# Convolution read from the PSUM bank without a padded tile, and low halves of the x and z weights made by VectorE

### What does this kernel compute?

```python
x = x + _L0_attn_ref(_layernorm(x), ...)      # a state-space mixer; the change is in here
x = x + _L0_xattn_ref(_layernorm(x), ctx_1024, ...)
x = x + _L0_ffn_ref(_layernorm(x), ...)

# the mixer's head; H=32 heads of P=64, G=8 groups of S=32, D_SSM=2048, K=4
zxbcdt = (hidden_states @ W_in + b_in) * mup_vector
z, xBC, dt = ...                              # 2048 | 2048 + 256 + 256 | 32 columns
conv = lax.conv_general_dilated(xBC_t, conv_w[:, None, :], (1,), [(K - 1, 0)], feature_group_count=CONV_DIM)
xBC = silu(conv + conv_b)                     # causal, depthwise, 4 taps along the tokens
x, Bm, Cm = ...
```

### What was edited?

The convolution reads the chunk's PSUM bank itself: ScalarE writes the last tap with the folded bias straight into `conv` (four buffers instead of two), VectorE adds the other three taps from the bank and corrects the first three columns of each batch element with one small addition (`edges`). The scaled taps and biases are made once by GpSimd in seven small operations. The projection uses six PSUM banks instead of four, the `cb` products two instead of four. VectorE makes the low halves of x2 to x15 and z2 to z15, ScalarE all high halves.

```diff
--- before.py
+++ after.py
@@ -30,7 +30,8 @@
 GJ = GC // P
 HEADS = NG * NH
 TAPS = 4
-PADT = T + TAPS - 1
+NCONV = 4
+PROJ_BANKS = (4, 5, 6, 7, 0, 1)
 NBC = 4
 NCH = 1 + NBC + 4 * NG
 NPAR = 8
@@ -132,8 +133,8 @@
 HI_ENGINE = {u: "act" for u in STREAM}
 LO_ENGINE = {u: "pool" for u in STREAM}
 for _u in STREAM:
-    if _u[0] == "z" and _u[1] % 2 and _u[1] >= 2 * GJ:
-        HI_ENGINE[_u] = LO_ENGINE[_u] = "dve"
+    if _u[0] in ("x", "z") and _u[1] >= GJ:
+        LO_ENGINE[_u] = "dve"
     if _u[0] == "down" or _u[0] == "out" and _u[1] >= 4 or _u in (("k", 0), ("v", 0)):
         LO_ENGINE[_u] = "dve"
     if _u[0] in ("gate", "up") and _u[1] >= FFN_DVE:
@@ -241,8 +242,11 @@
                                             ("u", "e", "w1", "inverse", "lnw", "rest", "da", "dt"))
     da_hi = ms("da_hi", [T, NB, HEADS], F32R)
     da_lo = ms("da_lo", [T, NB, HEADS], F32R)
-    pad = ms("pad", [P, 2, NB, PADT])
-    conv = ms("conv", [P, 2, NB, T])
+    taps = ms("taps", [P, NCH, TAPS])
+    tap_bias = ms("tap_bias", [P, NCH, TAPS])
+    base = ms("base", [P, NCH])
+    edge = ms("edge", [P, NCH, TAPS - 1])
+    conv = ms("conv", [P, NCONV, NB, T])
     bc_silu = ms("bc_silu", [P, NBC, TOK])
     cb = ms("cb", [T, 4, NB * 2, T])
     with ExitStack() as start_ctx:
@@ -325,7 +329,7 @@
     v_done, v_hi_done, v_lo_done = sem("v_done"), sem("v_hi_done"), sem("v_lo_done")
     zeros_made = sem("zeros_made")
     const_dve, const_pool, rate_done = sem("const_dve"), sem("const_pool"), sem("rate_done")
-    x_biased = sem("x_biased")
+    x_biased, taps_made = sem("x_biased"), sem("taps_made")
     proj_done, drained, silu_done = sem("proj_done"), sem("drained"), sem("silu_done")
     conv_done = [sem(f"conv_done{i}") for i in range(2)]
     u_turned, u_out, soft, soft_exp, inverse_done, dt_step = (sem(n) for n in ("u_turned", "u_out", "soft", "soft_exp", "inverse_done", "dt_step"))
@@ -399,6 +403,17 @@
         return w_lo[:, place(unit), a:b]
 
 
+    def proj_bank(c):
+        return banks[PROJ_BANKS[c % len(PROJ_BANKS)]]
+
+    def wait_read(eng, c):
+
+        if c in CONVS:
+            v = CONVS.index(c)
+            eng.wait_ge(conv_done[v % 2], TAPS * (v // 2 + 1))
+        else:
+            eng.wait_ge(drained, c + 1)
+
     def ln_bank(m):
         return banks[((4, 5), (6, 7), (7, 6))[m // NB][m % NB]][:, 0:KD * T].rearrange("p (k t) -> p k t", k=KD)
 
@@ -438,6 +453,7 @@
         eng.wait_ge(scale_dve, NSPREAD // 2)
 
 
+    TAPS_STEPS = 7
     GAP_STEPS = 4
     TAIL = 4 * (NPAIR - 1)
     SHARED = [1, NSLOT - 2, NSLOT - 1]
@@ -554,11 +570,11 @@
                     pe.wait_ge(v_lo_done, 3)
                 if c == 3:
                     pe.wait_ge(k_lo_done, 3)
-                if c >= 4:
-                    pe.wait_ge(drained, c - 3)
+                if c >= len(PROJ_BANKS):
+                    wait_read(pe, c - len(PROJ_BANKS))
                 for k in range(KD):
                     w = slice(k * P, (k + 1) * P)
-                    ins = matmul_split(pe, banks[4 + c % 4][:, 0:TOK], hi(unit)[:, w], lo(unit)[:, w], xt_hi[:, k, :], xt_lo[:, k, :],
+                    ins = matmul_split(pe, proj_bank(c)[:, 0:TOK], hi(unit)[:, w], lo(unit)[:, w], xt_hi[:, k, :], xt_lo[:, k, :],
                                        k == 0, k == KD - 1)
                 ins.then_inc(proj_done, 1)
 
@@ -594,10 +610,12 @@
                     pe.wait_ge(silu_done, NBC)
                     pe.wait_ge(u_out, 1)
                     pe.wait_ge(k_lo_done, 4)
+                    if g >= 3:
+                        pe.wait_ge(cb_out, g - 2)
                     rows = slice((g - 1) * ST, g * ST)
                     for n in range(NB * 2):
                         b, q = n // 2, n % 2
-                        ins = pe.matmul(banks[g - 1][0:T, n * T:(n + 1) * T], bc_silu[rows, q, tok(b)], bc_silu[rows, 2 + q, tok(b)],
+                        ins = pe.matmul(banks[2 + (g - 1) % 2][0:T, n * T:(n + 1) * T], bc_silu[rows, q, tok(b)], bc_silu[rows, 2 + q, tok(b)],
                                         start=True, stop=True)
                     ins.then_inc(cb_done, 1)
 
@@ -669,6 +687,8 @@
             pe.wait_ge(cb_out, 4)
             segments(0)
             pe.wait_ge(drained, NCH)
+            for i in range(2):
+                pe.wait_ge(conv_done[i], TAPS * len(CONVS) // 2)
             for s in range(NG + 1):
                 if 0 < s < NG:
                     segments(s)
@@ -948,7 +968,7 @@
 
             def drain(c):
                 act.wait_ge(proj_done, c + 1)
-                bank, (kind, n) = banks[4 + c % 4], CHUNKS[c]
+                bank, (kind, n) = proj_bank(c), CHUNKS[c]
                 if kind == "dt":
                     act.activation(u_heads[:], bank[0:HEADS, 0:TOK], ACT.Identity, bias=bias[0:HEADS, 0:1],
                                    scale=par[0:HEADS, 0, MUP_:MUP_ + 1]).then_inc(drained, 1)
@@ -957,18 +977,18 @@
                                    scale=par[:, c, MUP_:MUP_ + 1]).then_inc(drained, 1)
                 else:
                     v = CONVS.index(c)
-                    if v >= 2:
-                        act.wait_ge(conv_done[v % 2], TAPS * (v // 2))
-                    act.activation(pad[:, v % 2, :, TAPS - 1:], bank[:, 0:TOK].rearrange("p (b t) -> p b t", b=NB), ACT.Identity,
-                                   bias=bias[:, c:c + 1], scale=par[:, c, MUP_:MUP_ + 1]).then_inc(drained, 1)
+                    if v >= NCONV:
+                        act.wait_ge(silu_done, v - NCONV + 1)
+                    act.activation(conv[:, v % NCONV].rearrange("p b t -> p (b t)"), bank[:, 0:TOK], ACT.Identity,
+                                   bias=base[:, c:c + 1], scale=taps[:, c, TAPS - 1:TAPS]).then_inc(drained, 1)
 
             def silu_of(v):
                 act.wait_ge(conv_done[v % 2], TAPS * (v // 2 + 1))
                 to = bc_silu[:, v, :] if v < NBC else xs[:, v - NBC, :]
-                act.activation(to, conv[:, v % 2].rearrange("p b t -> p (b t)"), ACT.Silu).then_inc(silu_done, 1)
+                act.activation(to, conv[:, v % NCONV].rearrange("p b t -> p (b t)"), ACT.Silu).then_inc(silu_done, 1)
 
             drain(0)
-            act.wait_ge(const_pool, 1)
+            act.wait_ge(taps_made, TAPS_STEPS)
             split_hi("bc", 0, 1)
             drain(1)
             act.wait_ge(u_turned, 1)
@@ -995,7 +1015,7 @@
                 for j in range(4):
                     c = 1 + NBC + 4 * g + j
                     drain(c)
-                    while v < len(CONVS) and CONVS[v] <= c - 2:
+                    while v < len(CONVS) and CONVS[v] <= c - 3:
                         silu_of(v)
                         v += 1
                     if g < NG - 1:
@@ -1173,9 +1193,6 @@
                     pool.tensor_tensor(lo(unit), raw(unit), hi(unit).bitcast(F32), ALU.subtract).then_inc(lo_done["pool"], 1)
 
             pool.memset(zeros[:], 0.0).then_inc(zeros_made, 1)
-            for i in range(2):
-                ins = pool.memset(pad[:, i, :, 0:TAPS - 1], 0.0)
-            ins.then_inc(const_pool, 1)
             pool.memset(eps[:], EPS).then_inc(const_pool, 1)
             pool.dma_start(ident[:], d["ident"]).then_inc(ident_in, 16)
             pool.dma_start(par[:], d["par"]).then_inc(par_in, 16)
@@ -1186,6 +1203,24 @@
             pool.dma_start(below_raw[:], d["below"]).then_inc(tok_in, 16)
             pool.dma_start(mask_raw[:].rearrange("t (b s) -> t b s", b=NB), d["mask"].to_broadcast([T, NB, S])).then_inc(mask_in, 16)
             split_lo("start")
+
+            made = [0]
+
+            def made_link(ins):
+                made[0] += 1
+                ins.then_inc(taps_made, 1)
+                pool.wait_ge(taps_made, made[0])
+
+
+            pool.wait_ge(par_in, 32)
+            made_link(pool.tensor_tensor(taps[:], par[:, :, TAP_:TAP_ + TAPS], par[:, :, MUP_:MUP_ + 1].to_broadcast([P, NCH, TAPS]), ALU.mult))
+            made_link(pool.tensor_tensor(tap_bias[:], taps[:], par[:, :, BIAS_:BIAS_ + 1].to_broadcast([P, NCH, TAPS]), ALU.mult))
+            made_link(pool.tensor_scalar(edge[:, :, 2], tap_bias[:, :, 0], -1.0, None, ALU.mult))
+            made_link(pool.tensor_tensor(edge[:, :, 1], edge[:, :, 2], tap_bias[:, :, 1], ALU.subtract))
+            made_link(pool.tensor_tensor(edge[:, :, 0], edge[:, :, 1], tap_bias[:, :, 2], ALU.subtract))
+            made_link(pool.tensor_tensor(base[:], tap_bias[:, :, 3], edge[:, :, 0], ALU.subtract))
+            made_link(pool.tensor_tensor(base[:], base[:], par[:, :, CONVB_], ALU.add))
+            assert made[0] == TAPS_STEPS
             split_lo("bc")
             split_lo(("in", 0))
 
@@ -1374,30 +1409,38 @@
 
 
             def tap(v, k):
-                c = CONVS[v]
-                out, padded = conv[:, v % 2], pad[:, v % 2]
-                if k == 0:
+
+                c, back = CONVS[v], TAPS - 1 - k
+                of, to = proj_bank(c)[:, 0:TOK].rearrange("p (b t) -> p b t", b=NB), conv[:, v % NCONV]
```

(30 more changed lines are left out.)

### Where does the old version spend its time?

The page is one execution under the profiler, slowest core; times in us unless marked ns, Lnnn a source line. Parts: engine busy times, 40 slices in busy tenths (PEclk is TensorE's granted clock), DMA queues, the critical chain, the costliest instruction groups (busy, mean ns, idle before and its releaser), DMA issues.

```text
span 461.4 us, 8177 instructions; the slowest of 8 cores (453.7 to 461.4 us)
## 1 busy us (share of the span) xinstructions
PE 416.0 (90%) x2880; PEld 381.9 (83%) x2880; DVE 326.9 (71%) x699; ACT 243.3 (53%) x593; POOL 173.3 (38%) x170
## 2 busy tenths in 40 slices
PE   6596997967788696999999999999999999999996
PEld 6596887866776585889999999988999999999994
DVE  1669999898778786685554545565698777766762
ACT  2465635447334343545865666663565555555540
POOL 4256695627724534335673665772000000000000
PEclk8789797989659887999999999999999999999999
DMA  8923423520041202214031332230166666575401
GB/s 194 286 93 117 147 83 136 191 82 3 14 192 68 68 1 68 70 69 138 13 127 69 96 113 70 70 138 6 64 210 203 216 202 196 158 248 183 169 0 40
DMA packets 11207, 53.21 MB, mean 115 GB/s; under 512 B 1552, under 2 KB 2112, under 8 KB 11168
## 3 DMA queue, kind: packets, MB, share of 16 engines
q1 hardware_dynamic: 10288, 51.28, 33.4%
q0 software_dynamic: 336, 0.65, 0.8%
q10 hardware_dynamic: 544, 0.77, 0.6%
HBM read 52.24 MB, written 0.46 MB: 114 GB/s over the span
## 4 chain that ended last, share of the span: by engine, by line
PE 63%; DVE 22%; issue 5%; ACT 5%; DMA 3%; SPq 1%; ACTq 0%; DVEq 0%
PE bank L178 18%; PE bank L179 18%; PE bank L180 18%; DVE conv L1387 5%; DMA w_raw<-in_w_dram 3%; PE bank L646 2%; PE bank L747 2%; DVE conv L1383 2%; DVE steps_lo L1415 2%; PE bank L638 2%; DVE part L1469 1%; DVE rstd L1471 1%; DVE w_lo L1294 1%; ACT square L1026 1%; ACT w_hi L888 1%
## 5 line engine op out<-in xcount | busy, mean ns | idle before, releaser
L178 PE MATMUL bank<-xt,w_hi 128*128 128x224 f32 x476 | 135.2, 284 | 13.8 <-ACT pad L962 11.1
L1173 POOL TENSOR_TENSOR w_lo<-w_raw,w_hi 128x512 fp32r<-128x512 f32 x83 | 108.5, 1326 | 93.8 <-ACT w_hi L888 93.7
L179 PE MATMUL bank<-xt,w_hi 128*128 128x224 f32 x476 | 134.0, 281 | 0.0
L180 PE MATMUL bank<-xt,w_lo 128*128 128x224 f32 x476 | 133.3, 280 | 0.0
L888 ACT ACTIVATE w_hi<-w_raw 128x512 fp32r<-128x512 f32 x186 | 107.5, 624 | 6.5 <-DMA w_raw<-in_w_dram 6.4
L178 PEld LDWEIGHTS bank<-xt,w_hi 128*128 128x128 f32 x476 | 94.3, 198 | 18.7 <-issue 14.8
L179 PEld LDWEIGHTS bank<-xt,w_hi 128*128 128x128 f32 x476 | 94.3, 198 | 1.6
L180 PEld LDWEIGHTS bank<-xt,w_lo 128*128 128x128 f32 x476 | 94.4, 198 | 0.0
L1294 DVE TENSOR_TENSOR w_lo<-w_raw,w_hi 128x512 fp32r<-128x512 f32 x109 | 71.9, 707 | 6.1 <-ACT w_hi L888 6.0
L1387 DVE SCALAR_TENSOR_TENSOR conv<-pad,par,conv 128x224 f32<-128x224 f32 x60 | 40.6, 715 | 0.7
L1142 ACT ACTIVATE silu<-bank 128x224 f32<-128x224 f32 x33 | 11.8, 357 | 53.1 <-PE bank L180 53.1
(11 more groups left out here) (204 smaller groups left out, 897.4 us busy)
## 6 DMA issues: line engine op xcount, KB each, us to landing
w_raw<-in_w_dram SPq DMA_DIRECT2D x63, 768.0 KB, 4.4
w_raw<-in_w_dram SPq DMA_DIRECT2D x3, 256.0 KB, 6.5
c_raw<-in_ctx_t_dram ACTq DMA_DIRECT2D x2, 376.0 KB, 8.2
x<-in_x_dram SPq DMA_DIRECT2D x2, 224.0 KB, 11.5
out_dram<-x SPq DMA_DIRECT2D x2, 224.0 KB, 2.4
b_out<-in_b_out_dram POOLq DMA_DIRECT2D x1, 224.0 KB, 8.5
par<-in_par_dram POOLq DMA_DIRECT2D x1, 148.0 KB, 8.3
mask_raw<-in_mask_dram POOLq DMA_DIRECT2D x1, 82.0 KB, 12.2
```

Of the source, the lines that this page charges most:

```text
L178: pe.matmul(out, w_hi, x_hi, start=start, stop=False)
L179: pe.matmul(out, w_hi, x_lo, start=False, stop=False)
L180: return pe.matmul(out, w_lo, x_hi, start=False, stop=stop)
L1173: pool.tensor_tensor(lo(unit), raw(unit), hi(unit).bitcast(F32), ALU.subtract).then_inc(lo_done["pool"], 1)
```

### How fast was the old version?

| | |
|---|---|
| time, median of 3 runs | 461.69 us (461.44 to 462.95) |
| the profiled execution: its time | 463.22 us |
| its span, slowest core (all cores 453.7 to 461.4) | 461.4 us |
| mean granted TensorE clock of that core | 0.933 of full speed |
| busy over the span: PE, DVE, ACT, POOL | 416.0, 326.9, 243.3, 173.3 us |

### Faster or slower?

New time over old: 0.9642, so faster.

The changed kernel takes 444.99 us (median of 4 runs, 443.87 to 448.86), the kernel before 462.3 us in the same comparison. The ratio is 0.9642, 95% interval 0.9578 to 0.9705: faster by 16.5 us. The forecast was 451.5 us with a range of 446 to 457, so the direction and the place were right and the size was too small.

The account below looks back on a forecast made before the run. TensorE's 57.6 us was taken as the projection's floor, above VectorE's 54 us; with some 3 us of waits and up to 1 us of small GpSimd operations, about 61 us instead of 71, hence 451.5 us, range 446 to 457.

Parts of the forecast that it names:

- VectorE's long taps are GpSimd's doing: Projection, 33 to 104 us: VectorE's SBUF-only taps are held up by GpSimd's subtractions, five taking 10.10 instead of 2.02 us.
- VectorE's new work: 54 us: Projection: VectorE needs 27 us for ten convolution pairs, 18 us for low halves, about 9 us for the rest.
- Low halves: Projection: VectorE makes 28 low halves at about 0.65 us, 18 us, against six copies and six subtractions before.
- A pair of convolutions: Projection: 2.4 us plus two short edge additions, about 2.7 us on VectorE, against 3.1 us undisturbed before.
- masks, steps and bias: Projection: VectorE's remaining work beside convolution pairs and low halves, about 9 us of its 54 us.
- TensorE waits about 3 us: Projection: some 3 us of waits at hand-overs, on top of TensorE's 57.6 us.
- The small GpSimd operations ahead cost up to 1 us: Ahead of the projection's first convolutions: seven small GpSimd operations add up to 1 us to the stage.
- Nothing behind the stage changes: Behind the projection: nothing changes and TensorE is nearly full there, so the 10 us gained arrive at the end.
- TensorE's 57.6 us is the higher floor, so the stage takes 61 us instead of 71: Projection: TensorE's 57.6 us exceeds VectorE's 54 us; with waits and small operations the stage takes about 61 us.
- a TensorE clock lower in a denser stage: Projection: a milder miss in which a lower TensorE clock gives back some microseconds; no chance of its own given.

### Why the direction was right and the size too small

The change speeds the kernel up, 462.3 to 445.0 us, because VectorE is no longer held up by GpSimd in the projection. There the stage, from VectorE's first multiply-add to its last, fell from 69.2 to 51.0 us on the median of the eight cores. That is the main cause, and it was put to the test from both sides. In the kernel before, five taps (multiply-adds of the convolution) from the padded tile in SBUF took 10.10 us beside GpSimd's subtractions and 2.02 us elsewhere. With only the low halves moved from GpSimd to VectorE the kernel took 452.2 us (ratio 0.9753), with taps of 0.45 us in the stretch where GpSimd had held them up. With only the convolution moved to PSUM it took 450.0 us (0.9723), and no tap of the profiled core was over 0.449 us although GpSimd subtracted beside them. When GpSimd was given 20 useless subtractions, the version with the padded tile went from 452.2 to 467.5 us, with five taps at 5.89 us. Alone the two halves shorten the stage by 10.1 and 14.3 us, together by 18.2 us: they remove the same stalls, so their gains do not add. How much of the 14.3 us comes from the shorter convolution and the two more banks, which that kernel also has, was not separated.

Point by point:

- *VectorE's long taps are GpSimd's doing.* Right, as above. The Trainium skill, page "SBUF — State Buffer", section "Who interferes with whom", has the rule behind it: a VectorE instruction with two SBUF inputs contends with a GpSimd instruction that reads SBUF, and one with a single SBUF input outside the two-port modes does not. By that rule the new taps, which read one input from PSUM, are safe; the runs agree, with at most 0.45 us beside GpSimd. One detail of the reading was off: the long taps do not lie over low halves alone. Between them GpSimd made its first two scan steps, and the longest tap, 4.48 us, began at 64.5 us, in these (GpSimd's timeline before):

```profile
64.26 1.97 POOL L1222 TENSOR_TENSOR steps_hi<-da_hi,tri 112x448 fp32r<-112x448 f32 x2
```

- *VectorE's new work: 54 us.* Nearly right: 50.2 us in the 55 us from 33 to 88 us. Low halves 18.4 us (18 forecast). A pair of convolutions 2.45 us (2.7 forecast). That leaves 7 us for masks, steps and bias (9 forecast).
- *TensorE waits about 3 us.* Right: 3.7 us, against 13.4 us before on the profiled core.
- *The small GpSimd operations ahead cost up to 1 us.* About right: the first multiply-add starts 1.0 us later on the median core (31.8 to 32.9 us), and ScalarE waits 2.4 us for the last of them on the profiled one. The kernel before had one more pass ahead of it, at 30.3 us, so counted from the first pass of all the delay is 2.6 us.
- *Nothing behind the stage changes.* Nearly right: from the last multiply-add to the end it took 356.0 us before and 357.4 us after.
- *TensorE's 57.6 us is the higher floor, so the stage takes 61 us instead of 71.* This is the step that failed: 57.6 us was TensorE's busy time in the kernel before, and it was taken as the least that its matmuls need. The same matmuls (432 records against 431) kept TensorE busy for 51.3 us, and the stretch took 55 us: 51.3 busy and 3.7 waiting, where the forecast had 57.6 and 3. The 57.6 us held matmuls at the lower of TensorE's two clocks, 1.2 GHz.

The windows of the kernel before show the mis-sized term directly. In 46 to 53 us, behind a wait of 2.3 us that ended at 44.8 us and around one of 1.0 us, the granted clock was 0.51, and TensorE made 30 matmuls in 6.0 us of busy time; in the next 7 us, at full clock, it made 63 in 7.0 us.

```profile
46.00:53.00 7.00, 6.00 (x30) 5.76 (x29) 6.89 (x12) 4.33 (x11) 3.61 (x4) 0.51 0.43 159
53.00:60.00 7.00, 7.00 (x63) 6.78 (x62) 6.86 (x15) 5.20 (x12) 6.18 (x12) 1.00 0.33 112
```

A clock of 0.88 over 71 us means about 17 us at half clock, (1 - 0.88) / 0.5 x 71; 0.97 over 55 us means about 3 us. The 14 us less at half speed are worth up to 7 us of matmul time, and 6.3 us is what the busy time fell by. That waits bring the low clock was tested: with two waits put into the changed kernel TensorE waited 6.2 us more, and the stage grew by 10.9 us on the median core. One core had the same waits as three others, 10.4 us, but a clock of 0.79 instead of 0.89, and needed 69.1 instead of 62.3 to 62.5 us; what makes the clock differ at equal waits is not shown. The Trainium skill, page "TensorE: Matmul & The Clock Gate", section "HAM oscillation — how this bites in real kernels", describes a kernel whose waits for data send TensorE back to its low clock; the trace agrees, with a clock of 0.50 behind one of the waits put in, of 4.31 us.

The forecast named the clock only as a danger ("a TensorE clock lower in a denser stage"). It came the other way round: the denser stage had the higher clock, 0.97 against 0.88. The low clock followed the waits, most of which the change removed. With 51.3 us for TensorE, the same sum would have given 54.3 us for the stretch plus up to 1 us, and a time of 445 to 446 us. From the kernel before alone the full-clock rate was to be had, 63 matmuls in 7 us: an estimate from it for 431 matmuls is 48 us. The 51.3 us lie above it, about 1.6 us of that by the 3 us still spent at half clock; the rest stays open.

Two things were not in the forecast in numbers. The two more banks matter little: with four the stage was 2.1 us longer and TensorE waited 4.3 instead of 3.7 us on the median core, with VectorE undisturbed and its pairs of convolutions at 2.5 to 3.0 us. And the step from the low halves moved alone to both parts of the change, 8.1 us of the stage, goes with ten pairs of convolutions at 2.45 instead of 3.04 us, waits of 3.7 instead of 7.1 us, and a clock of 0.97 instead of 0.94; how they share it was not separated. Only about 5 us of the 8.1 arrive by the ratios: the stage starts 1.9 us later, and what follows it takes 1.2 us longer.

### What carries over to other kernels?

When one instruction shape has a median of 0.45 us and a maximum of 4.48 us, look at what the other engines do at that moment before counting it as work: here a cure came from either side, by taking GpSimd's SBUF subtractions away or by letting VectorE read PSUM. And when a change removes TensorE's waits, do not take its old busy time as the floor: multiply the matmuls by their time at full clock for the floor (48 us here, 51.3 measured, 57.6 in the kernel before), since part of the old busy time may be matmuls at half clock behind the waits. Two remedies for one stall do not add up; their gains alone were 10.1 and 14.3 us of the stage, together 18.2 us.

### What did the runs show of the hardware?

- A VectorE pass from SBUF can be held up for longer than one GpSimd instruction: single taps took up to 4.48 us beside subtractions of 1.25 to 1.73 us and two scan steps of 1.97 us together, and two steps of normally 1.15 us took 9.51 us. Of the five taps of 10.10 us, four took 1.33 to 1.54 us and one 4.48 us. With spare subtractions that wait for each other, five taps took 5.89 us, about one subtraction each. The Trainium skill, page "SBUF — State Buffer", section "Summary: rules for kernel authors", has the second of the two blocked until the first one finishes. That fits the shorter delays here; the tap of 4.48 us was held up for longer than any one instruction of GpSimd at the time.
- GpSimd is slowed too, mostly by less: its spare subtractions took 1.04 us at the shortest, 1.07 us beside taps from the padded tile and up to 1.37 us beside VectorE's low halves. With the low halves moved alone, one of the last two subtractions of GpSimd in the stage took 2.71 us. From the tile views of the padded kernel with spare subtractions and of the one without:

```profile
L1240 POOL TENSOR_TENSOR x_dt<-x_dt x20: 1038/1067/1368, 53.0 to 75.8; 112x512 f32<-112x512 f32 x20
...
L1173 POOL TENSOR_TENSOR w_lo<-w_raw,w_hi x3: 1405/1427/2708, 31.6 to 83.2; 128x512 fp32r<-128x512 f32 x3
```

- Tiny operations are hit as well: the addition on six columns took up to 1.14 us instead of 0.16 us (in the kernel with only the convolution moved; 0.93 us in the changed one).
